# First attention queries in the last adjacency tile, and later waits in the front of a graph kernel

## What was changed

The first queries (tile 0, layer 0) are computed inside the last adjacency tile, at its chunk 6, into bank 0, and kept in two small buffers of their own; the last tile is therefore written out after a loop over tiles 1 to 4. The scores start as soon as those buffers are filled and four tiles of values are kept; the waits for the last sum, values and low keys stand ahead of the third score block. The wait for the correlation copies moves from before tile 0 to behind it, the wait for all weights from before tile 1 to the gate terms at its chunk 3, and ScalarE issues the weight loads two at a time. The h2 product moves to the gate terms and into bank 6, and the transposes of the correlation move behind keys and values.

```diff
@@ -136,6 +136,7 @@
         q_hi, q_lo = at("q_hi", 72, N, F32R), at("q_lo", 84, N, F32R)
+        q0_hi, q0_lo = at("q0_hi", 44, TW, F32R), at("q0_lo", 56, TW, F32R)
         probs_all = at("probs", 96, PROBS * HEADS * TW)
@@ -492,21 +493,32 @@
                 if c >= SPLITS:
                     high_part(0, 0, c, hi_front)
-                    dst, src = weights[c - SPLITS]
-                    act.dma_start(dst[:, :], src).then_inc(loaded, 16)
+                    for dst, src in weights[2 * (c - SPLITS):2 * (c - SPLITS + 1)]:
+                        act.dma_start(dst[:, :], src).then_inc(loaded, 16)
                 if c == CHUNKS - 1:
                     corr_cols_of(0)
-            with act.Fori(1, TILES) as t:
+            def q_hi_of(dst, job, src):
+                act.wait_ge(side_ready, job + 1)
+                copy(dst, src).then_inc(q_hi_kept, 1)
+            def front_tile(t):
                 for c in range(CHUNKS):
...
                     if c == 6:
                         gate_relu_of(t - 1)
+                    if c == 9 and isinstance(t, int):
+                        q_hi_of(q0_hi[:, :], first_q[0], bank(0))
                     if c == 10:
...
                         corr_cols_of(t)
+            with act.Fori(1, TILES - 1) as t:
+                front_tile(t)
+            front_tile(TILES - 1)
...
@@ -776,6 +781,7 @@
                 pe.wait_ge(agg_kept, tau + 1)
+                pe.wait_ge(loaded, 16 * 8)
                 pe.matmul(ps[:, tile(tau)], wh_s[:, P:2 * P], plane_x[:, tile(tau)], start=True, stop=False)
@@ -783,12 +789,17 @@
             def h2_of(tau):
-                pe.wait_ge(gate_relu, tau + 1)
-                pe.matmul(ps[:, tile(tau)], wh_s[:, 2 * P:3 * P], plane_x[:, tile(tau)], start=True,
+                pe.wait_ge(corr_kept, CREDIT + tau + 1)
+                pe.matmul(bank(6), wh_s[:, 2 * P:3 * P], plane_x[:, tile(tau)], start=True,
                           stop=True).then_inc(h2_ready, 1)
+            def first_queries():
+                pe.wait_ge(y0_cols, CREDIT + 1)
+                pe.matmul(bank(0), wq_s[:, 0:P], plane_y[:, 0:TW], start=True, stop=True).then_inc(side_ready, 1)
             def kv0_of(tau):
                 pe.wait_ge(y0_kept, CREDIT + tau + 1)
+                pe.wait_ge(gate_relu, tau + 1)
                 pe.matmul(bank(7), wk_s[:, 0:P], y_stage[:, :], start=True, stop=True).then_inc(kv_ready, 1)
@@ -802,35 +813,42 @@
             front = (h0_hi, h0_lo, hi_front, lo_front)
             pe.wait_ge(h0_kept, TILES)
-            pe.wait_ge(uc_kept, TILES)
             pe.wait_ge(ident_set, 2)
...
                     corr_to_columns(0)
                 adj_chunk(0, 0, c, *front)
-            pe.wait_ge(loaded, 16 * 8)
-            with pe.Fori(1, TILES) as t:
+            pe.wait_ge(uc_kept, TILES)
+            def front_tile(t):
                 for c in range(CHUNKS):
                     if c == 3:
                         gate_of(t - 1)
-                    if c == 6:
                         h2_of(t - 1)
-                    if c == 8:
-                        corr_to_columns(t)
+                    if c == 6 and isinstance(t, int):
+                        first_queries()
                     if c == 9:
                         kv0_of(t - 1)
+                        corr_to_columns(t)
                     adj_chunk(0, t, c, *front)
+            with pe.Fori(1, TILES - 1) as t:
+                front_tile(t)
+            front_tile(TILES - 1)
...
                 pe.wait_ge(tanh_done, BLOCKS * (TILES * b + t) + g + 1)
-                terms = ((k_hi[b], q_hi), (k_hi[b], q_lo), (k_lo[b], q_hi))
+                high, low = q_hi[:, t * TW:(t + 1) * TW], q_lo[:, t * TW:(t + 1) * TW]
+                if (b, t) == (0, 0):
+                    high, low = q0_hi[:, :], q0_lo[:, :]
+                terms = ((k_hi[b], high), (k_hi[b], low), (k_lo[b], high))
                 for i, (k, q) in enumerate(terms):
...
                         half = slice(h * DH, (h + 1) * DH)
                         mm = pe.matmul(bank(HEADS * (g % SLOTS) + h), k[half, g * P:(g + 1) * P],
-                                       q[half, t * TW:(t + 1) * TW], start=(i == 0), stop=(i == len(terms) - 1))
+                                       q[half, :], start=(i == 0), stop=(i == len(terms) - 1))
                 mm.then_inc(scores_ready, 1)
@@ -875,8 +893,7 @@
             def queries(b, t, job):
-                if not isinstance(job, int) or job > 0:
-                    pe.wait_ge(side_done, job)
+                pe.wait_ge(side_done, job)
                 pe.matmul(bank(7), wq_s[:, b * P:(b + 1) * P], plane_y[:, tile(t)], start=True, stop=True).then_inc(
@@ -890,12 +907,14 @@
-            pe.wait_ge(agg_kept, TILES)
-            pe.wait_ge(k0_lo, TILES - 1 + CREDIT)
-            pe.wait_ge(v0_kept, TILES - 1)
-            pe.wait_ge(y0_cols, CREDIT + TILES - 1)
             def score_batch(b, t, k):
                 for g in range(k * BATCH, (k + 1) * BATCH):
+                    if (b, t, g) == (0, 0, 2):
+                        pe.wait_ge(agg_kept, TILES)
+                        pe.wait_ge(v0_kept, TILES - 1)
+                        pe.wait_ge(k0_lo, TILES - 1 + CREDIT)
+                        pe.wait_ge(y0_cols, CREDIT + TILES - 1)
                     score(b, t, g)
@@ -944,8 +963,8 @@
             batches = [(b, t, k) for b in range(LAYERS) for t in range(TILES) for k in range(BATCHES)]
-            queries(0, 0, 0)
             pe.wait_ge(side_done, first_q[0] + 1)
+            pe.wait_ge(v0_kept, TILES - 2)
             score_batch(0, 0, 0)
@@ -1117,7 +1136,7 @@
                 dve.wait_ge(kv_ready, 2 * tau + CREDIT)
                 dve.wait_ge(y0_cols, CREDIT + tau)
-                dve.tensor_tensor(out=y_stage[:, :], in0=ps[:, tile(tau)], in1=relu_stage[:, :], op=ALU.add).then_inc(
+                dve.tensor_tensor(out=y_stage[:, :], in0=bank(6), in1=relu_stage[:, :], op=ALU.add).then_inc(
                     y0_kept, 1)
@@ -1133,7 +1152,13 @@
                 if c == 4:
                     norm_sum_of(0)
-            with dve.Fori(1, TILES) as t:
+            def q_lo_of(lo, hi, n, src):
+                dve.wait_ge(q_hi_kept, n + 1)
+                sub(lo, src, hi).then_inc(side_done, 1)
+            def front_tile(t):
                 for c in range(CHUNKS):
@@ -1144,8 +1169,14 @@
                     if c == 9:
                         y0_of(t - 1)
+                    if c == 10 and isinstance(t, int):
+                        q_lo_of(q0_lo[:, :], q0_hi[:, :], 0, bank(0))
                     if c == 11:
                         k0_lo_of(t - 1)
+            with dve.Fori(1, TILES - 1) as t:
+                front_tile(t)
+            front_tile(TILES - 1)
             agg_of(TILES - 1)
...
```

More of the change, by code:

```diff
@@ L526, in k_hi_of @@
                 copy(k_hi[b][:, tile(tau)], bank(7)).then_inc(k_hi_kept, 1)
-            def q_hi_of(t, job):
-                act.wait_ge(side_ready, job + 1)
-                copy(q_hi[:, tile(t)], bank(7)).then_inc(q_hi_kept, 1)
             def tanh_tile(b, t, after):
@@ L542, in _ @@
             for b in range(LAYERS):
-                if b == 0:
-                    q_hi_of(0, 0)
                 def first(g):
@@ L556, in first @@
                     if g == 19:
-                        q_hi_of(1, second_q[b])
+                        q_hi_of(q_hi[:, TW:2 * TW], second_q[b], bank(7))
                 tanh_tile(b, 0, first)
@@ L571, in later @@
                         if g == 19 and not isinstance(t, int):
-                            q_hi_of(t + 1, f + 3)
+                            q_hi_of(q_hi[:, tile(t + 1)], f + 3, bank(7))
                         if g == 19 and isinstance(t, int) and b == 0:
-                            q_hi_of(0, first_q[1])
+                            q_hi_of(q_hi[:, 0:TW], first_q[1], bank(7))
                     tanh_tile(b, t, later)
@@ L1171, in v_of @@
                 copy(v_rows[b][:, tile(tau)], bank(7)).then_inc(side_done, 1)
-            def q_lo_of(t, n):
-                dve.wait_ge(q_hi_kept, n + 1)
-                sub(q_lo[:, tile(t)], bank(7), q_hi[:, tile(t)]).then_inc(side_done, 1)
             def rows_of(tau, job):
@@ L1205, in _ @@
             for b in range(LAYERS):
-                if b == 0:
-                    q_lo_of(0, 0)
                 f = last_tile[b]
@@ L1230, in _ @@
                     v_of(1, TILES - 1, f + 2)
-                q_lo_of(1, TILES * b + 1)
+                q_lo_of(q_lo[:, TW:2 * TW], q_hi[:, TW:2 * TW], TILES * b + 1, bank(7))
                 def tile_t(t):
@@ L1244, in tile_t @@
                     if not isinstance(t, int):
-                        q_lo_of(t + 1, TILES * b + t + 1)
+                        q_lo_of(q_lo[:, tile(t + 1)], q_hi[:, tile(t + 1)], TILES * b + t + 1, bank(7))
                     elif b == 0:
-                        q_lo_of(0, TILES)
+                        q_lo_of(q_lo[:, 0:TW], q_hi[:, 0:TW], TILES, bank(7))
```

## The program it belongs to

```python
corr = hidden @ hidden.T
corr = corr / jnp.linalg.norm(corr, axis=1, keepdims=True)
A = A_Global + corr
hw = hidden @ w_h.T
h0, h1, h2 = jnp.split(hw, 3, axis=-1)
f0, f1 = jnp.split(A @ h0 @ w_hf.T, 2, axis=-1)
x = h2 + jax.nn.relu(f0 + h1) * f1
for b in range(2):                       # two heads of 64
    q, k, v = (split_heads(x @ w[b].T) for w in (wq, wk, wv))
    att = tanh(q @ k.T) @ v              # per head
    x = x + jax.nn.relu(att @ ffn_w[b].T + ffn_b[b])
# cosine similarity of all pairs, the top 3 of each row, their weighted sum,
# then layernorm, two Chebyshev convolutions (4 products with adj) and layernorm
```

## Baseline

| | before |
|---|---|
| median of the timed runs, us | 1337.0 |
| the profiled execution, its own time, us | 1338.33 |
| its span, us | 1336.6 |
| TensorE matmul, busy us (share) | 1250.6 (94%) |
| VectorE, busy us (share) | 742.8 (56%) |
| ScalarE, busy us (share) | 858.9 (64%) |
| share of TensorE in the chain that ended last | 79% |

### Profiler output for the unedited kernel

The page is one execution under the profiler, slowest core; times in us unless marked ns, Lnnn a source line. Parts: engine busy times, 40 slices in busy tenths (PEclk is TensorE's granted clock), DMA queues, the critical chain, the costliest instruction groups (busy, mean ns, idle before and its releaser), DMA issues.

```text
span 1336.6 us, 18719 instructions
## 1 busy us (share of the span) xinstructions
PE 1250.6 (94%) x6102; PEld 810.7 (61%) x6102; DVE 742.8 (56%) x824; ACT 858.9 (64%) x1027; POOL 199.7 (15%) x253
## 2 busy tenths in 40 slices
PE   8999999999999999999987776579999999999996
PEld 7677644444454444444445555327887778888774
DVE  4777500101000010111129999988888889888996
ACT  4576556555555555555549987717777778777673
POOL 0212100000000000000003688850000000000332
PEclk9999999999999999999999888889999999999998
DMA  7888300000001000000005100149998889999983
GB/s 255 312 276 295 125 0 1 0 1 0 1 0 48 1 9 0 9 9 8 9 10 211 30 24 24 26 145 328 329 330 299 314 309 325 332 337 327 307 316 117
DMA packets 58481, 193.84 MB, mean 145 GB/s; under 512 B 7424, under 2 KB 11264, under 8 KB 58304
## 3 DMA queue, kind: packets, MB, share of 16 engines
q1 hardware_dynamic: 54432, 184.51, 39.5%
q0 software_dynamic: 2704, 6.03, 1.6%
q10 hardware_dynamic: 1296, 2.62, 0.6%
HBM read 189.99 MB, written 3.15 MB: 144 GB/s over the span
## 4 chain that ended last, share of the span: by engine, by line
PE 79%; DVE 8%; POOL 7%; DMA 3%; issue 2%; ACT 1%; POOLq 0%; SPq 0%; DVEq 0%; ACTq 0%
PE ps L839 19%; PE ps L832 16%; PE ps L715 11%; PE ps L717 11%; PE ps L716 11%; DVE top_i L1325 3%; DVE top_v L1323 3%; POOL gather L383 3%; DMA raw_cheb<-in_adj_t 1%; POOL plane_x L403 1%; PE ps L732 1%; POOL exp_stage L398 1%; PE ps L880 1%; PE ps L848 1%; PE ps L761 1%
## 5 line engine op out<-in xcount | busy, mean ns | idle before, releaser
L538 ACT ACTIVATE probs<-ps 128x1024 f32<-128x1024 f32 x288 | 271.5, 1030 | 147.7 <-PE ps L832 147.7
L433 ACT ACTIVATE hi_cheb<-raw_cheb 128x1024 fp32r<-128x1024 f32 x253 | 266.4, 1059 | 99.1 <-PE ps L717 71.1
L1069 DVE TENSOR_TENSOR lo_cheb<-raw_cheb,hi_cheb 128x1024 fp32r<-128x1024 f32 x253 | 308.2, 1242 | 38.3 <-ACT hi_cheb L433 32.0
L839 PE MATMUL ps<-probs,v_rows 128*64 128x512 f32 x1152 | 262.9, 598 | 0.0
L839 PEld LDWEIGHTS ps<-probs,v_rows 128*64 128x64 f32 x1152 | 76.4, 136 | 149.3 <-issue 124.3
L832 PE MATMUL ps<-q_hi,k_hi 64*128 64x512 f32 x576 | 123.5, 422 | 1.5 <-DVE q_lo L1069 1.5
L335 POOL TENSOR_TENSOR inv_norm<-squares,half_power 128x4 f32 x12 | 21.3, 1776 | 661.5 <-DVE squares L1189 540.9
L715 PE MATMUL ps<-hi_cheb,a_hi 128*128 128x512 f32 x288 | 118.4, 411 | 0.0
L832 PE MATMUL ps<-q_hi,k_lo 64*128 64x512 f32 x576 | 114.7, 390 | 0.0
L832 PE MATMUL ps<-q_lo,k_hi 64*128 64x512 f32 x576 | 114.3, 390 | 0.0
L717 PE MATMUL ps<-hi_cheb,a_lo 128*128 128x512 f32 x288 | 112.7, 391 | 0.0
(11 more groups left out here) (162 smaller groups left out, 1853.8 us busy)
## 6 DMA issues: line engine op xcount, KB each, us to landing
raw_cheb<-in_adj_t SPq DMA_DIRECT2D x264, 512.0 KB, 5.2
raw_front<-in_adj_t SPq DMA_DIRECT2D x72, 512.0 KB, 4.8
adj_kept<-in_adj_t SPq DMA_DIRECT2D x6, 512.0 KB, 10.6
x_rows_s<-in_x_rows SPq DMA_DIRECT2D x6, 256.0 KB, 4.2
plane_x<-in_x_cols SPq DMA_DIRECT2D x6, 256.0 KB, 6.2
plane_x<-in_x_rows ACTq DMA_DIRECT2D x1, 1536.0 KB, 6.1
y_scratch<-y_rows SPq DMA_DIRECT2D x6, 256.0 KB, 2.3
out_rows<-out_stage POOLq DMA_DIRECT2D x5, 256.0 KB, 5.2
```

What stands on the lines that cost most here:

```text
L433: return act.activation(dst, src, ACT.Copy)
L538: act.activation(probs[g % PROBS], ps[:, HEADS * s * TW:HEADS * (s + 1) * TW], ACT.Tanh).then_inc(tanh_done, 1)
L839: mm = pe.matmul(bank(6)[h * DH:(h + 1) * DH, :], v_rows[b][:, g * P + h * DH:g * P + (h + 1) * DH], probs[g % PROBS][:, h * TW:(h + 1) * TW],
L1069: return dve.tensor_tensor(out=dst, in0=a, in1=b.bitcast(F32), op=ALU.subtract)
```

## On the chip

New time over old: 0.9966, so close to no change.

The changed kernel takes 1332.6 us (median of 7 runs, 1329.74 to 1335.23) against 1337.01 us (7 runs, 1335.39 to 1338.29): a ratio of 0.9966, 95% interval 0.9953 to 0.998, so 4.5 us faster (2.7 to 6.3). Timed twice more, beside the kernel before each time, the same kernel gave 0.9947 (0.993 to 0.9963) and 0.9961 (0.9948 to 0.9975), which is 7.1 and 5.2 us.

A forecast was written before the change was run, and what follows sets the result against it. The prediction took TensorE to bound the kernel where the change acts. Gains of 4.3 (start of tile 1) and 2.4 (end of tile 5) make 6.7 us, less a few tenths for late chunks: 1330.5 us, between 1327.5 and 1334.0.

The forecast's parts named there:

- The start of tile 0: Tile 0's start: TensorE's 1.47 us wait counted as nothing, since the adjacency stream saturates a little later and takes it back.
- The start of tile 1: Tile 1's start: without the weight wait of 2.93 us, the third chunk begins near 48.5, not 52.88; 4.3 us gained.
- The end of tile 5: Last adjacency matmul to first score: 3.45 us go, the query product costs about 1.02 inside the tile; 2.4 us gained.
- Moving products together: Products grouped on TensorE: their number stays the same, so nothing was counted.
- Everything later shifts along: Attention, cosines and Chebyshev passes: each microsecond taken from TensorE in the front moves them by as much.
- The way to a slower kernel: Front: low clock from small stream gaps, stalls from unlooped tile code; ends near 1339 us; slower by over 0.2%: chance 0.04.

## Review

### Why the prediction held, and which term was too large

The change made the kernel faster because two waits of TensorE in its front are gone: that for a small weight ahead of tile 1 (2.9 us), and that for the first queries behind tile 5 (3.45 us from the last adjacency matmul to the first score). Done alone, the weights part (issued in pairs, waited for at the gate terms) gave 3.5 us and the queries part 3.2 us; all the rest gave 0.4 us with an interval around zero. The three add to 7.1 us, which is what the whole change gave beside them on the same chip (ratio 0.9947); in two other comparisons it gave 4.5 us (0.9966, the first) and 5.2 us (0.9961). In the traces, times are counted below from ScalarE's first copy, which stands ahead of all that was changed, since the inputs land at a different moment in each execution. The forecast was 6.5 us, 1330.5 us with a range from 1327.5 to 1334.0; measured were 1332.6. Direction and range held; the central value was 2.1 us too fast.

The points in turn.

- *The start of tile 0, where TensorE waited 1.47 us, counted as nothing because the saturated stream of chunks would take it back.* Right. With only this wait and the merged products moved, tile 0 began without its 1.47 us of idle time, and the wait ahead of tile 1 grew from 2.9 to 4.35 us. The time stayed (0.9997, 0.9985 to 1.0008). What took it back in that kernel was the weight. In the whole change, where nothing waits for the weight, it is the stream of chunks that the forecast named: the gate terms come only 0.3 us earlier than with the weights part alone (39.8 against 40.16 us behind the first copy), so a little is kept.
- *The start of tile 1, counted as 4.3 us.* This is the term that was too large, for two reasons. It was read as the distance from 52.88, where the third chunk of tile 1 began, to about 48.5, where its low part was ready, and so held about 2.9 us of waiting and about 1.6 us of matmuls at the low clock (some eight of the twelve in two chunks were slow). At the third chunk it came out: with the weights part alone TensorE got there 4.3 us earlier than in the trace that was read (38.17 against 42.46 us behind the first copy). But the forecast put what follows at nothing, as the later chunks were to have slack, and there 0.6 us are lost again, mostly in a new wait of 0.33 us for the sum that the gate terms read: at the gate terms the lead is 3.7 us (40.16 against 43.85). The second reason weighs more. The weight's wait comes each time, 2.93, 2.86 and 2.85 us in three traces that left it as it was, but the low clock doesn't: the granted clock was 0.50 behind the first of these waits and 1.00 behind the other two. In the trace of the kernel before without it the gate terms come at 42.15, so there the term is only 2.0 us.
- *The end of tile 5, where 3.45 us passed between the last adjacency matmul and the first score, less 1.02 for the query product inside the tile, counted as 2.4 us.* Right, a little small. From the gate terms to the first score it takes 107.07 us in place of 109.8; with the queries alone moved 107.20, which is 2.6 us less. The query product costs 0.85 us in the tile, not 1.02, because the length of a row holds the tail of a matmul that overlaps the next one.
- *Moving products together, counted as nothing.* Right within what can be timed: 0.2 us over five tiles.
- *Everything later shifts along.* Held, but with a scatter as large as a part of the gain. In the first pair of traces the changed kernel led by 6.5 us at the first cosine and by 3.9 at the end; in the pair taken side by side by 6.4 and 6.9 (with the inputs' moment in it). The stretch from the first cosine to the first split Chebyshev product took 212.4, 214.1 and 215.7 us in three executions of the changed kernel, with the same instructions, and 213.9 and 214.0 in two of the kernel before. So the change doesn't set them. The granted clock of the stretch was 0.89 in the shortest and 0.86 to 0.87 in the other four; that the clock makes the difference is not shown.
- *The way to a slower kernel, by the low clock from small gaps in the stream and by stalls in the code of the tile that is no longer looped.* It didn't come: in all three traces of the changed kernel the granted clock is 1.00 from tile 0 to the first score, and the tile written out shows no stall.

So from the first copy to the first score the change is worth 5.1 us where the kernel before keeps its clock (151.98 less 146.89, the pair taken side by side), and 6.9 where it meets the low clock. The three measured gains, 4.5, 7.1 and 5.2 us, average 5.6, between the two; how much of their spread comes from the low clock was not measured. How often the kernel before meets it was not counted; of its two traces and the one with only the queries moved, one of three did.

The Trainium skill, "TensorE: Matmul & The Clock Gate" (Part 1: The HAM clock gate), says that the clock of TensorE has two states, half and full, and that the number of slow matmuls in one and the same kernel differs from run to run, since the gate watches on a rhythm of its own. By that rule the traces agree: in a run of matmuls they start 0.43 or 0.23 us apart, but for one or two at each switch, and nearly the same wait stands with and without the low clock behind it.

### What to carry over

A low clock seen behind a wait of some three microseconds in one trace may be a chance, not a constant (here one trace of three had it): count the wait in full and the low clock by how often it is seen, and take a second trace of the kernel before where the term matters. A wait that is removed is worth its length less what stands right behind it; the timelines of the engines that feed TensorE give that remainder. And align two traces at the first event that the change can't touch: here the inputs came 1.1 us apart, a quarter of the measured gain.

### What the runs showed of the hardware

- Input rows landed at times that differ: ScalarE's first copy began between 10.42 and 11.84 us in ten traces.
- The last weight, of 1 KB, took 8.1 us from issue to landing in the kernel before, while the 512 KB chunks beside it took 5.5 (median) and the 128 KB weights ahead of it 3.8 to 6.6: beside full queues a load's size said little of its delay here. The Trainium skill, "DMA: Bandwidth & Descriptors" (Queues, rings and completion order), says that each DMA engine takes turns between the queues packet by packet. Chunks that come later where the weights are issued faster agree with this: the gate terms stood 0.4 to 0.6 us later in three traces with pairs than in the one with single weights.
- Waits of 2.85 and 2.86 us left the granted clock at 1.00; one of 2.93 was followed by about eight matmuls at 0.50, one of 4.35 by twelve.
- Filling such a wait with matmuls that nobody reads kept the clock up in its trace and made the kernel 2.4 us slower (1.0018, 1.0008 to 1.0029), though the front was no longer than before. Where that is lost was not found.
